# One-step interleaving of sims and AVs in attention, and LayerNorms applied in two ScalarE passes

### What does this kernel compute?

```python
def _layernorm(x, axis=-1, eps=1e-5):
    m = jnp.mean(x, axis=axis, keepdims=True)
    v = jnp.var(x, axis=axis, keepdims=True)
    return (x - m) / jnp.sqrt(v + eps)

# attention: x is (4, 4096, 1024), 16 heads of 64
xn = (x - mu) / jnp.sqrt(var + LN_EPS) * gamma
q = xn @ Wq
k, v = jnp.split(xn @ Wkv, 2, axis=-1)
...
q = apply_rotary(q, cos, sin) * DHEAD ** (-0.5)
k = apply_rotary(k, cos, sin)
kt = jnp.einsum('bhnd,hde->bhne', k, W_bilinear)
sim = jnp.einsum('bhid,bhjd->bhij', q, kt)
attn = jax.nn.softmax(sim, axis=-1)
out = jnp.einsum('bhij,bhjd->bhid', attn, v)
...
return out @ Wo

# mixture: top 2 of 8 experts, 1024 -> 2048 -> 1024, all experts computed
h = jax.nn.relu(jnp.einsum('td,ehd->eth', xt, W1) + b1[:, None, :])
y = jnp.einsum('eth,eoh->eto', h, W2) + b2[:, None, :]
out = jnp.einsum('eto,te->to', y, comb)

x = x + attn_ref(_layernorm(x), ...)
x = x + ffn_ref(_layernorm(x), ...)
```

### Which lines change?

Two things change. In the attention the order in which a block's sims, exponentials and AVs are written goes from pairs of steps to single steps. In all LayerNorms the normalization `x * rstd - mean * rstd`, one ScalarE pass whose bias VectorE computed from the square root, becomes two ScalarE passes, `x - mean` and then the product with rstd; VectorE computes `-mean` ahead of the square root.

```diff
@@ ln_block, first of its two LayerNorms (the second is changed alike)
                 lambda e: e.reciprocal(a_rs[:, rsb:rsb + 1], a_rs[:, rsb:rsb + 1]),
+                lambda e: e.tensor_scalar(out=a_rs[:, rsb + 2:rsb + 3], in0=a_mv[:, 0:1],
+                                          scalar1=-1.0, scalar2=None, op0=ALU.mult),
             ], waits=deps)
-            l2 = P.op("scalar", lambda e: e.activation(
-                out=a_rs[:, rsb + 1:rsb + 2], in_=a_rs[:, rsb:rsb + 1], func=AF.Sqrt),
-                waits=[l1])
-            l2b = P.op("vector", lambda e: e.tensor_scalar(
-                out=a_rs[:, rsb + 2:rsb + 3], in0=a_mv[:, 0:1],
-                scalar1=a_rs[:, rsb + 1:rsb + 2], scalar2=-1.0,
-                op0=ALU.mult, op1=ALU.mult), waits=[l2])
-            l2c = P.op("scalar", lambda e: e.activation(
-                out=a_ln1[:], in_=src, func=AF.Identity,
-                scale=a_rs[:, rsb + 1:rsb + 2], bias=a_rs[:, rsb + 2:rsb + 3]),
-                waits=[l2b])
+            l2 = P.chain("scalar", [
+                lambda e: e.activation(out=a_rs[:, rsb + 1:rsb + 2],
+                                       in_=a_rs[:, rsb:rsb + 1], func=AF.Sqrt),
+                lambda e: e.activation(out=a_ln1[:], in_=src, func=AF.Identity,
+                                       bias=a_rs[:, rsb + 2:rsb + 3], scale=1.0),
+                lambda e: e.activation(out=a_ln1[:], in_=a_ln1[:], func=AF.Identity,
+                                       scale=a_rs[:, rsb + 1:rsb + 2], bias=0.0),
+            ], waits=[l1])
...
@@ sim_pass
-                    for p in range(8):
-                        emit_sims(2 * p)
-                        emit_sims(2 * p + 1)
-                        if p >= 1:
-                            emit_avs(2 * p - 2)
-                            emit_avs(2 * p - 1)
-                        emit_exps(2 * p)
-                        emit_exps(2 * p + 1)
-                    emit_avs(14)
+                    for js in range(16):
+                        emit_sims(js)
+                        emit_exps(js)
+                        if js >= 1:
+                            emit_avs(js - 1)
                     emit_avs(15)
...
@@ the FFN's LayerNorm
-            l3a = P.op("vector", (lambda rsb: lambda e: e.tensor_scalar(
-                out=f_rs[:, rsb + 2:rsb + 3], in0=f_mv[:, 0:1],
-                scalar1=f_rs[:, rsb + 1:rsb + 2], scalar2=-1.0,
-                op0=ALU.mult, op1=ALU.mult))(rsb), waits=[l2])
-            l3 = P.op("scalar", (lambda src, rsb: lambda e: e.activation(
-                out=f_xn, in_=src, func=AF.Identity,
-                scale=f_rs[:, rsb + 1:rsb + 2], bias=f_rs[:, rsb + 2:rsb + 3]))(src, rsb),
-                waits=[l3a] + ([fxn_free] if fxn_free else []))
+            l3 = P.chain("scalar", [
...
+                (lambda src, rsb: lambda e: e.activation(
+                    out=f_xn, in_=src, func=AF.Identity,
+                    bias=f_rs[:, rsb + 2:rsb + 3], scale=1.0))(src, rsb),
+                (lambda rsb: lambda e: e.activation(
+                    out=f_xn, in_=f_xn, func=AF.Identity,
+                    scale=f_rs[:, rsb + 1:rsb + 2], bias=0.0))(rsb),
+            ], waits=[l1] + ([fxn_free] if fxn_free else []))
```

More of the change, by code:

```diff
@@ L315, in ln_block @@
                 lambda e: e.reciprocal(a_rs[:, rsb:rsb + 1], a_rs[:, rsb:rsb + 1]),
[L316 to L327, removed]
+                lambda e: e.tensor_scalar(out=a_rs[:, rsb + 3:rsb + 4], in0=a_mv[:, 2:3],
+                                          scalar1=-1.0, scalar2=None, op0=ALU.mult),
+            ], waits=[l2])
+            l4 = P.chain("scalar", [
+                lambda e: e.activation(out=a_rs[:, rsb + 1:rsb + 2],
+                                       in_=a_rs[:, rsb:rsb + 1], func=AF.Sqrt),
+                lambda e: e.activation(out=dst, in_=a_ln1[:], func=AF.Identity,
+                                       bias=a_rs[:, rsb + 3:rsb + 4], scale=1.0),
+                lambda e: e.activation(out=dst, in_=dst, func=AF.Identity,
+                                       scale=a_rs[:, rsb + 1:rsb + 2], bias=0.0),
+            ], waits=[l3] + (gamma_mul or []))
             l5 = P.op("vector", lambda e: e.tensor_tensor(
                 out=dst, in0=dst, in1=a_gbc, op=ALU.mult),
-                waits=[l4c, "gbc0", "gbc1"])
+                waits=[l4, "gbc0", "gbc1"])
             return l5
@@ L895, in build_nc @@
                     f_rs[:, rsb:rsb + 1], f_rs[:, rsb:rsb + 1]))(rsb),
+                (lambda rsb: lambda e: e.tensor_scalar(
+                    out=f_rs[:, rsb + 2:rsb + 3], in0=f_mv[:, 0:1],
+                    scalar1=-1.0, scalar2=None, op0=ALU.mult))(rsb),
             ], waits=[res_labels[m]])
-            l2 = P.op("scalar", (lambda rsb: lambda e: e.activation(
-                out=f_rs[:, rsb + 1:rsb + 2], in_=f_rs[:, rsb:rsb + 1], func=AF.Sqrt))(rsb),
-                waits=[l1], signal=L(tag))
-            l3a = P.op("vector", (lambda rsb: lambda e: e.tensor_scalar(
-                out=f_rs[:, rsb + 2:rsb + 3], in0=f_mv[:, 0:1],
-                scalar1=f_rs[:, rsb + 1:rsb + 2], scalar2=-1.0,
-                op0=ALU.mult, op1=ALU.mult))(rsb), waits=[l2])
-            l3 = P.op("scalar", (lambda src, rsb: lambda e: e.activation(
-                out=f_xn, in_=src, func=AF.Identity,
-                scale=f_rs[:, rsb + 1:rsb + 2], bias=f_rs[:, rsb + 2:rsb + 3]))(src, rsb),
-                waits=[l3a] + ([fxn_free] if fxn_free else []))
+            l3 = P.chain("scalar", [
+                (lambda rsb: lambda e: e.activation(
+                    out=f_rs[:, rsb + 1:rsb + 2], in_=f_rs[:, rsb:rsb + 1],
+                    func=AF.Sqrt))(rsb),
+                (lambda src, rsb: lambda e: e.activation(
+                    out=f_xn, in_=src, func=AF.Identity,
+                    bias=f_rs[:, rsb + 2:rsb + 3], scale=1.0))(src, rsb),
+                (lambda rsb: lambda e: e.activation(
+                    out=f_xn, in_=f_xn, func=AF.Identity,
+                    scale=f_rs[:, rsb + 1:rsb + 2], bias=0.0))(rsb),
+            ], waits=[l1] + ([fxn_free] if fxn_free else []))
             l_tr = P.op("tensor", lambda e: [
```

### What did one profiled run look like?

How to read it: one execution, slowest core, us unless ns; L and a number is a source line. 1 busy time by engine, 2 the same in 40 slices (tenths; PEclk the granted TensorE clock), 3 DMA queues, 4 the chain that set the end, 5 groups by cost and what they waited for, 6 DMA issues and landing times. The chain is left out here.

```text
span 5538.9 us, 42728 instructions; the slowest of 8 cores (5504.9 to 5539.5 us)
## 1 busy us (share of the span) xinstructions
PE 4062.3 (73%) x15474; PEld 1446.6 (26%) x15474; DVE 971.4 (18%) x1750; ACT 1616.2 (29%) x1747; POOL 41.6 (1%) x66
## 2 busy tenths in 40 slices
PE   4444477777777444567777776539999999999999
PEld 1111011111111111111111111214444444444444
DVE  2333410000000333200000003440101011110101
ACT  1111044445545111254555451111121212112121
POOL 0000000000000000000000000000000000000000
PEclk9666555555555666555555555759999999999999
DMA  4333000000000432000000001400303303123031
GB/s 80 61 61 53 1 0 0 0 0 0 1 0 0 84 61 46 0 1 0 0 0 0 0 0 31 107 1 1 61 1 61 61 1 61 20 42 61 1 76 46
DMA packets 34672, 150.06 MB, mean 27 GB/s; under 512 B 2828, under 2 KB 2957, under 8 KB 32294
## 3 DMA queue, kind: packets, MB, share of 16 engines
q0 software_dynamic: 23952, 111.51, 11.2%
q1 hardware_dynamic: 10518, 35.83, 2.0%
HBM read 250.39 MB, written 8.39 MB: 47 GB/s over the span
## 5 line engine op out<-in xcount | busy, mean ns | idle before, releaser
L667 ACT ACTIVATE arena<-PB,arena 128x1024 bf16<-128x1024 f32 x1024 | 1087.1, 1112 | 1094.4 <-PE PB L687 807.9
L687 PE MATMUL PB<-arena 128*128 128x512 bf16 x2048 | 959.9, 616 | 36.8 <-ACT arena L667 36.5
L658 PE MATMUL PB<-arena 64*128 64x512 bf16 x2048 | 606.0, 588 | 440.1 <-ACT arena L667 440.1
L1036 PE MATMUL PB<-arena 128*128 128x512 bf16 x4096 | 894.0, 379 | 29.8 <-ACT arena L1017 29.8
L1010 PE MATMUL PB<-arena 128*128 128x512 bf16 x4096 | 892.0, 380 | 0.0
L1017 ACT ACTIVATE arena<-PB,arena 128x512 bf16<-128x512 f32 x512 | 352.9, 689 | 1441.8 <-PE PB L1010 1441.8
L1036 PEld LDWEIGHTS PB<-arena 128*128 128x128 bf16 x4096 | 396.1, 98 | 520.3 <-issue 51.0
L1010 PEld LDWEIGHTS PB<-arena 128*128 128x128 bf16 x4096 | 401.1, 98 | 485.0 <-issue 4.4
L1052 DVE SCALAR_TENSOR_TENSOR arena<-PB,arena 128x512 f32<-128x512 f32 x256 | 192.3, 751 | 1627.5 <-PE PB L1036 1409.5
L658 PEld LDWEIGHTS PB<-arena 64*128 64x128 bf16 x2048 | 128.7, 102 | 1041.4 <-issue 1040.5
L707 DVE COPY arena<-PB 1x512 f32<-1x512 f32 x64 | 44.1, 689 | 1995.8 <-PE PB L687 1995.8
(11 more groups left out here) (131 smaller groups left out, 1309.3 us busy)
## 6 DMA issues: line engine op xcount, KB each, us to landing
arena<-wkv POOLq DMA_DIRECT2D x32, 1024.0 KB, 8.3
arena<-w1t POOLq DMA_DIRECT2D x8, 4096.0 KB, 25.3
arena<-w2t POOLq DMA_DIRECT2D x8, 4096.0 KB, 24.8
arena<-x_roll SPq DMA_DIRECT2D x48, 512.0 KB, 3.4
arena<-wq POOLq DMA_DIRECT2D x8, 1024.0 KB, 8.8
out<-arena SPq DMA_DIRECT2D x16, 512.0 KB, 2.6
arena<-wo POOLq DMA_DIRECT2D x1, 2048.0 KB, 15.7
arena<-costab SPq DMA_DIRECT2D x2, 512.0 KB, 4.3
```

Of the source, the lines that this page charges most:

```text
L658: l_sim = P.op("tensor", (lambda sb, hp, ksl, qsl: lambda e: e.matmul(pb[sb], a_kT[hp * 64:(hp + 1) * 64, ksl], a_qT[hp * 64:(hp + 1) * 64 ...
L667: l_exp = P.op("scalar", (lambda par, pr: lambda e: e.activation(out=a_pt2[par], in_=PB[:, par * 1024:(par + 1) * 1024], func=AF.Exp, bias ...
L687: e.matmul(pb[ob][0:128, :], a_v[:, js * VTW + h * (DH + 1): js * VTW + h * (DH + 1) + 128], pt, start=(js == 0), stop=(js == 15)))(
L1036: last = e.matmul(pb[b], f_hT[:, hf * 512 + m4 * 128: hf * 512 + (m4 + 1) * 128], f_w2[:, hf * D + oh * 512: hf * D + (oh + 1) * 512], sta ...
```

### How fast was the old version?

| | |
|---|---|
| time, median of 2 (range) | 5700.48 us (5621.94 to 5779.02) |
| the profiled execution's own time | 5541.06 us |
| its span, slowest core of the page | 5538.9 us |
| spans of the 8 cores | 5504.9 to 5539.5 us |
| busy: TensorE / ScalarE / VectorE | 4062.3 (73%) / 1616.2 (29%) / 971.4 us (18%) |
| mean granted TensorE clock, per core | 0.714 to 0.732 |
| the same from 700 to 1200 us (attention, first pass) | 0.50 |
| the same from 4100 to 5538 us (experts) | 1.00 |

### What was predicted before the run?

The prediction took the attention to be bound by a queue-order loop between exponentials, AVs and sims. About -680 us there and +100 us for LayerNorms made about -580 us, so 5050 us, within 4860 and 5290 us.

### What happened to the run time?

Run time went down by 10.2%.

The changed kernel takes 4982.9 us (median of 11 runs, 4978.11 to 5359.67), the kernel before 5654.87 us (median of 10, 5538.24 to 5861.58). The ratio is 0.8981, 95% interval 0.8965 to 0.8998: faster by about 10%.

The account below looks back on a forecast made before the run.

Parts of the forecast that it names:

- a mixture: Attention passes: gain of 680 us, taken between 500 us at half clock and up to 790 us if the clock rises.
- The step: Attention, per exponential step: 1.41 us instead of 1.97 at half clock, about 1.08 us at full clock.
- This step of the prediction: Attention at full clock: ScalarE bounds the step at about 1.08 us, worth up to -790 us.
- The edge of a block: Attention, at a block's edge: some 4.4 us without exponentials, expected to stay.
- The clock: TensorE in attention: nearly full at half clock, so full clock might come for most of each block, up to -790 us.
- Each LayerNorm: All 80 LayerNorms: a round trip less but a second ScalarE pass, about +1.25 us each, mostly exposed, +100 us.
- The sum of -580 us: Whole kernel: -680 us in the attention and +100 us in the LayerNorms, giving 5050 us.
- The way to a slower end: Attention: exponential-to-AV chain keeps TensorE in its old rhythm; only the LayerNorms' 100 us is left, 5800 us; slower 0.015.
- the rival: Attention: each wait in TensorE's queue still holds back what is behind, keeping the old rhythm, 5800 us; slower 0.015.

### Why was the prediction right?

The main cause of the outcome: with two probability buffers, an exponential waited for AV matmuls that stood in TensorE's queue behind sims, and the last of those sims waited for the exponential just ended. So in each pair of steps ScalarE stood idle, for 1.17 us at full clock and 1.82 us at half. With single steps the AVs run under the next exponential, and the exponentials' idle time fell from 1094.4 to 425.4 us at 1.11 us each. The order alone gave 4901.66 us (ratio 0.8803); four buffers instead of two, with the old order, gave 4761.46 us, which shows that it was this loop. The new order makes the loop shorter and does not open it: two steps at full clock went from 3.29 to 2.32 us, where with four buffers they took 2.06 us.

- The attention was said to gain 680 us, a mixture of 500 (half clock throughout) and up to 790 (full clock). Busy and idle time of the exponentials together fell by 654 us. That a shorter loop and a higher clock would give this was right. The nearness of the size is partly luck, as the weight of the mixture was chosen and not worked out, and two misses, told next, went against each other.
- The step was sized too short at either clock. At half clock 1.41 us was forecast and 1.52 measured. The missing part is between an AV pair and the sims behind it, which start 0.97 us after the AVs (1318.33 to 1319.30) instead of the 0.85 assumed; the new order has that change of shape twice as often as the old one. TensorE is then busy without a gap and sets the pace.
- At full clock ScalarE was expected to bound the step at 1.08 us. This step of the prediction was wrong: the measured step is 1.16 us (2.32 for two), and what bounds it is still the loop, in which an AV waits 0.40 us for its exponential, the sims start 0.53 us behind the AV, and the exponential two steps on waits 0.20 us for the sims. ScalarE is the bound only with four buffers, at 1.03 us a step. Estimates from the measured steps, over 14 steps in each of 64 blocks, are 403 us of gain at half clock throughout and 726 at full; inside the blocks 611 us were gained (the 654 less the 43 of the next point).
- The edge of a block was expected to stay at 4.4 us. It did not: the exponentials' wait there fell to 3.44 us where the clock was full, and the 64 of them together from 287 to 244 us. These 43 us were put at nothing in the sum and made up for part of the longer steps.
- The clock was expected to rise because TensorE would be nearly full at half clock. It did, in most blocks after about four steps, and fell again behind the edge. This was worth part of the gain: with the old order and two extra matmuls in each pair of steps the clock rose to 0.86 in the attention, and the kernel took 5307.82 us against 5541.5.
- Each LayerNorm was put at +1.25 us, 100 us in all. The timelines give +1.08 us, since each of the two passes takes 1.15 us and not 1.24, and the kernel with the LayerNorms of before spans 78 us less. The term was too large by about 20 us; that it was exposed was right.
- The sum of -580 us met -559 us in the two spans (5538.9 to 4979.6). The forecast of 5050 us lay 67 us above the measured 4982.9 mostly because it was taken from a point between the profiled execution (5541 us) and the median of two times (5700 us), and the ratio compares with times of before near 5541 us.
- The way to a slower end was that TensorE stays in its old rhythm, so that only the LayerNorms' cost is left. It did not come about: the wait of 1.8 us for AVs in each of 448 pairs is gone, and the sims end 415.9 of the 425.4 us that are left. What the rival feared, a wait in TensorE's queue that holds back what is behind it, remains in the shorter loop.

### What carries over to other kernels?

When two engines hand work to each other and both are half idle, follow the loop: which wait ends last, what stands ahead of its releaser in that engine's queue, and what that in turn waits for. Such a loop can be cut by the order in which the work is queued or by more buffers; here two more buffers were worth more than the order (4761 against 4902 us, both with the LayerNorms of before), and the order left a shorter loop in place; both together were not run. Here a busier TensorE also got a higher clock (0.82 in place of 0.50 in the first pass), so the fix was worth more than the steps at half clock say, but the clock alone left the loop and most of its cost in place (5308 against 5541 us, with 579 us still spent waiting for AVs). And dropping a round trip between engines of 0.47 us by a second pass of 1.15 us over the data is a loss where the LayerNorms are exposed: 78 us over 80 of them.

### What did the runs show of the hardware?

- The sims behind a pair of AVs start about 0.1 us later than matmuls of one shape would: 0.53 us at full clock (1302.89 to 1303.42), where full-height matmuls in a row start 0.22 us apart and two would make 0.43 us, and 0.97 instead of 0.85 us at half clock. The weights of the sims are loaded only at the end of it (1303.41). In the experts a matmul over 8 partitions is followed 0.32 us later by a full-height one (3810.58 to 3810.90 in the trace of the kernel before), instead of 0.22. The Trainium skill ("TensorEngine Tiling (Array Packing)", "Key Properties") says that changing the tiling mode drains TensorE; the trace agrees with a cost of that kind, though no run here isolates it.
- A 128x1024 Identity pass from SBUF takes 1.24 us with both scale and bias read from a column and 1.15 us with one of them a constant (means over 32 passes), the same for an f32 and a bf16 input.
- The full clock, once granted, held in the changed kernel with TensorE busy for 6.43 of 8 us, and in the old order with two extra matmuls in each pair of steps in a stretch that repeats every 3.29 us with gaps of 0.76 and 0.34 us.
- Exponentials queued without a gap follow each other faster than one takes: eight in 8.22 us, 1.03 us each, against 1.11 us for one. That is why the group's busy time is lower with four buffers (1056.6 us) than with two (1102.4 us).
